# A mixture-of-experts loop: routing weights copied to every partition by DMA, and a later down projection

## The edit

- The routing matmul is gone. The routing weights are transposed in fp32, stored once to DRAM, and read back with each row repeated on all 128 partitions into a ring of four experts, two at a time. These loads share the queue of the expert weights: in an iteration the weights of a pair are issued first, then the routing weights, which wait until VectorE has used the old ones.
- Gate and up banks are fixed for each half: banks 4 and 5, banks 6 and 7.
- The down projection comes two half experts behind the gate and up projections in TensorE's order, where it came one behind.
- VectorE multiplies SiLU by the routing weight, makes the low part of the half before, and multiplies by up. The cast to fp16 is on ScalarE, right behind the SiLU in its order.
- Ahead of the experts, VectorE forms the routing weights before it works on the shared expert's hidden values.
- Semaphores of the earlier gate stage are merged into two counters with the same waits; that part of the diff is left out here.

```diff
@@ tiles @@
+        mask_rows = nc.dram_tensor("mask_rows", (E, T), F32).ap()
-        mask_hl = take(G * E).bitcast(F16).rearrange("p (g e) -> p g e", g=G)[0:GT]
-        maskT = take(T // 2).bitcast(F16)
+        maskT = take(T)[0:E]
-        act = take(2 * HT).rearrange("p (s t) -> p s t", s=2)
+        gated = take(2 * HT).rearrange("p (s t) -> p s t", s=2)
+        mask_ring = take(4 * T, 0).rearrange("p (s t) -> p s t", s=4)
...
@@ sync engine, DMA queue @@
+            def masks_of(pair, s):
+                sp.dma_start(mask_ring[:, 2 * s:2 * s + 2, :],
+                             mask_rows[pair, :].unsqueeze(0).broadcast_to([128, 2, T])).then_inc(ld_mask[s], 16)
+            sp.wait_ge(maskt_done, 1)
+            sp.wait_ge(maskt_act, 1)
+            sp.dma_start(mask_rows, maskT[:, :]).then_inc(mask_stored, 16)
+            sp.wait_ge(mask_stored, 16)
+            for s in range(2):
+                masks_of(slice(2 * s, 2 * s + 2), s)
             with sp.Fori(0, LOOPS) as it:
                 for s in range(2):
                     sp.wait_ge(wlo_done, it * 4 + 2 * s + 3)
                     sp.dma_start(stage[:, 2 * s:2 * s + 2, :],
                                  w_experts[:, bass.ds(it * 4 + 4 + 2 * s, 2), :]).then_inc(ld_stage[s], 16)
+                    sp.wait_ge(gated_done, it * 8 + 4 * s + 4)
+                    masks_of(bass.ds(it * 4 + 4 + 2 * s, 2), s)
...
@@ TensorE @@
+            def hidden(slot, hf, n, first=False):
+                if not first:
+                    pe.wait_ge(silu_done, n - 1)
+                into_hidden(bank[4 + 2 * hf], slot, 0, hf, gate_mm)
+                if not first:
+                    pe.wait_ge(gu_done, n - 1)
+                into_hidden(bank[5 + 2 * hf], slot, 256, hf, uproj_mm)
             def down(slot, hf, n, last=False):
                 pe.wait_ge(alo_done, n + 1)
-                s = hf
                 for m in range(DC):
                     w_at = slice(512 + m * 128, 512 + (m + 1) * 128)
                     for i, (w, x) in enumerate(((whi, ahi), (whi, alo), (wlo, ahi))):
-                        mm = pe.matmul(bank[2 * hf + m][:, 0:HT], w[:, slot, w_at], x[:, s, :],
+                        mm = pe.matmul(bank[2 * hf + m][:, 0:HT], w[:, slot, w_at], x[:, hf, :],
                                        start=False, stop=last and i == 2, skip_group_check=True)
                 mm.then_inc(down_mm, 1)
+            def clear(hf):
+                for m in range(DC):
+                    pe.matmul(bank[2 * hf + m][:, 0:HT], zero_w[:, :], half(xhi, 0, 0), start=True, stop=False,
+                              skip_group_check=True)
             pe.wait_ge(wlo_done, 1)
             pe.wait_ge(xlo_done, 2)
-            for i in range(4):
-                pe.matmul(bank[i][:, 0:HT], zero_w[:, :], half(xhi, 0, 0), start=True, stop=False, skip_group_check=True)
-            into_hidden(bank[4], 3, 0, 0, gate_mm)
-            into_hidden(bank[5], 3, 256, 0, uproj_mm)
+            clear(0)
+            hidden(3, 0, 0, first=True)
             pe.wait_ge(aff_done, 1)
-            into_hidden(bank[6], 3, 0, 1, gate_mm)
-            into_hidden(bank[7], 3, 256, 1, uproj_mm)
+            hidden(3, 1, 1, first=True)
+            pe.wait_ge(mask_done, 1)
+            for hf in range(2):
+                for g in range(4):
+                    mm = pe.transpose(bank[2 + hf][0:E, g * GT:(g + 1) * GT], rest[:, 4 * hf + g, :], ident[0:GT, 0:GT])
+                mm.then_inc(maskt_mm, 1)
+            pe.wait_ge(wlo_done, 2)
+            hidden(0, 0, 2)
             down(3, 0, 0)
-            pe.wait_ge(mask_done, 1)
-            pe.wait_ge(act_done, 1)
-            for g in range(G):
-                mm = pe.transpose(bank[4][:, g * 64:g * 64 + 64].bitcast(F16)[:, 0:GT], mask_hl[:, g, :], ident_h[0:GT, 0:GT])
-            mm.then_inc(maskt_mm, 1)
+            hidden(0, 1, 3)
             pe.wait_ge(maskt_done, 1)
-            def four_experts(it, last=False):
-                r = 0
-                for j in range(4):
+            pe.wait_ge(maskt_act, 1)
+            clear(1)
+            down(3, 1, 1)
+            def next_experts(it, count):
+                for j in range(count):
+                    e = (j + 1) % 4
+                    pe.wait_ge(wlo_done, it * 4 + (j + 3))
                     for hf in range(2):
-                        n = it * 8 + (2 * j + hf + 2)
-                        if hf == 0:
-                            pe.wait_ge(wlo_done, it * 4 + (j + 2))
-                        for kind in range(3):
-                            old = r - 4
-                            steps = n - (2 * j + hf) + old // 3
-                            pe.wait_ge((silu_done, gu_done, act_done)[old % 3], steps + 1)
-                            b = bank[4 + r % 4]
-                            if kind == 0:
-                                into_hidden(b, j, 0, hf, gate_mm)
-                            elif kind == 1:
-                                into_hidden(b, j, 256, hf, uproj_mm)
-                            else:
-                                e = it * 4 + j
-                                pe.matmul(b[:, 0:HT], expert_sel[:, bass.ds(e, 1)].broadcast_to([128, 128]),
-                                          maskT[:, hf * HT:(hf + 1) * HT], start=True, stop=True).then_inc(mask_mm, 1)
-                            r += 1
-                        down((j - 1 + hf) % 4, 1 - hf, n - 1, last=last and j == 3 and hf == 1)
+                        n = it * 8 + (2 * j + hf + 4)
+                        hidden(e, hf, n)
+                        down(j % 4, hf, n - 2)
             with pe.Fori(0, LOOPS) as it:
-                four_experts(it)
-            four_experts(LOOPS, last=True)
-            down(3, 1, 2 * E + 1, last=True)
+                next_experts(it, 4)
+            next_experts(LOOPS, 3)
+            for hf in range(2):
+                down(3, hf, 2 * E + hf, last=True)
...
@@ ScalarE @@
-            def silu(b, s, n):
+            def silu(hf, n):
                 a.wait_ge(gate_mm, n + 1)
-                a.activation(sg[:, s, :], b[:, 0:HT], ACT.Silu).then_inc(silu_done, 1)
-            silu(bank[4], 0, 0)
-            silu(bank[6], 1, 1)
+                a.activation(sg[:, hf, :], bank[4 + 2 * hf][:, 0:HT], ACT.Silu).then_inc(silu_done, 1)
+            def high(hf, n, first=False):
+                a.wait_ge(gu_done, n + 1)
+                if not first:
+                    a.wait_ge(down_mm, n - 1)
+                a.activation(ahi[:, hf, :], gu[:, hf, :], ACT.Copy).then_inc(ahi_done, 1)
+            silu(0, 0)
+            silu(1, 1)
+            a.wait_ge(maskt_mm, 2)
+            a.activation(maskT[:, HT:2 * HT], bank[3][0:E, 0:HT], ACT.Copy).then_inc(maskt_act, 1)
+            high(0, 0, first=True)
+            high(1, 1, first=True)
             def four_experts(it, last=False):
                 for j in range(4):
                     for hf in range(2):
                         n = it * 8 + (2 * j + hf + 2)
-                        r = 3 * (2 * j + hf)
                         a.wait_ge(gu_done, n - 1)
-                        silu(bank[4 + r % 4], hf, n)
+                        silu(hf, n)
+                        high(hf, n)
...
@@ VectorE @@
-            def hidden(up_bank, mask_bank, s, n):
-                d.wait_ge(silu_done, n + 1)
-                d.wait_ge(uproj_mm, n + 1)
-                d.tensor_tensor(gu[:, s, :], sg[:, s, :], up_bank[:, 0:HT], ALU.mult).then_inc(gu_done, 1)
-                d.wait_ge(gu_done, n + 1)
-                if mask_bank is None:
-                    d.tensor_copy(act[:, s, :], gu[:, s, :]).then_inc(act_done, 1)
-                else:
-                    d.wait_ge(mask_mm, n - 1)
-                    d.tensor_tensor(act[:, s, :], gu[:, s, :], mask_bank[:, 0:HT], ALU.mult).then_inc(act_done, 1)
-                    d.wait_ge(down_mm, n - 1)
-                d.wait_ge(act_done, n + 1)
-                d.tensor_copy(ahi[:, s, :], act[:, s, :]).then_inc(ahi_done, 1)
-                d.wait_ge(ahi_done, n + 1)
-                d.tensor_tensor(alo[:, s, :], act[:, s, :], ahi[:, s, :], ALU.subtract).then_inc(alo_done, 1)
-            hidden(bank[5], None, 0, 0)
             d.wait_ge(aff_done, 1)
             for g in range(G):
                 ins = d.max(top[:, g, :], aff[:, g, :])
@@ -1446,24 +1455,42 @@
             link(d.tensor_scalar(den[:, 1, :], den[:, 0, :], 1e-9, None, ALU.add))
             link(d.reciprocal(den[:, 2, :], den[:, 1, :]))
             link(d.tensor_tensor(rest[:, :, :], aff[:, :, :], rest[:, :, :], ALU.subtract))
-            link(d.tensor_tensor(rest[:, :, :], rest[:, :, :], den[:, 2, :].unsqueeze(2).broadcast_to([GT, G, E]), ALU.mult))
-            link(d.tensor_copy(mask_hl[:, :, 0:E], rest[:, :, :]))
-            d.tensor_tensor(mask_hl[:, :, E:2 * E], rest[:, :, :], mask_hl[:, :, 0:E], ALU.subtract).then_inc(mask_done, 1)
```

(107 more changed lines are left out.)

## The program it belongs to

```python
B, S, H, I, E, K = (2, 128, 256, 128, 64, 8)
logits = jnp.einsum('bsh,he->bse', hidden_states.astype(jnp.float32), router_w)
affinity = jax.nn.sigmoid(logits)
top_scores, top_idx = jax.lax.top_k(affinity, K)
top_w = top_scores / (jnp.sum(top_scores, axis=-1, keepdims=True) + 1e-09)
one_hot = jax.nn.one_hot(top_idx, E, dtype=top_w.dtype)
router_mask = jnp.einsum('bske,bsk->bse', one_hot, top_w).astype(hidden_states.dtype)
shared = jnp.einsum('bsi,ih->bsh', jax.nn.silu(hidden_states @ shared_gate_w) * (hidden_states @ shared_up_w), shared_down_w)
gate_out = jnp.einsum('bsh,ehi->bsei', hidden_states, expert_gate_k)
up_out = jnp.einsum('bsh,ehi->bsei', hidden_states, expert_up_k)
expert_act = jax.nn.silu(gate_out) * up_out
routed = jnp.einsum('bsei,eih->bsh', expert_act * router_mask[..., None], expert_down_k)
return shared + routed
```

## The kernel as it stood

| what | value |
|---|---|
| median time, 3 runs | 684.44 us |
| span of the profiled execution | 684.3 us |
| TensorE matmul busy | 556.4 us (81%) |
| VectorE busy | 488.6 us (71%) |
| ScalarE busy | 259.1 us (38%) |
| GpSimd busy | 239.5 us (35%) |
| first routed expert's gate matmuls begin | 174.27 us |
| TensorE busy, 240 to 340 us | 93.13 us |
| VectorE busy, 240 to 340 us | 78.84 us |
| ScalarE busy, 240 to 340 us | 28.73 us |

### One profiled run, no edit

How to read it: one execution, slowest core, us unless ns; L and a number is a source line. 1 busy time by engine, 2 the same in 40 slices (tenths; PEclk the granted TensorE clock), 3 DMA queues, 4 the chain that set the end, 5 groups by cost and what they waited for, 6 DMA issues and landing times.

```text
span 684.3 us, 11875 instructions
## 1 busy us (share of the span) xinstructions
PE 556.4 (81%) x4348; PEld 409.1 (60%) x4348; DVE 488.6 (71%) x956; ACT 259.1 (38%) x464; POOL 239.5 (35%) x165
## 2 busy tenths in 40 slices
PE   6899583287899999999999999999987886996425
PEld 5575372166566666666666666666665575864213
DVE  0546778945677777777777777777776688616977
ACT  2356754703122332223222232223223376631734
POOL 6423298720132233222332233322332594100700
PEclk9899855577799999999999999999998795555556
DMA  8420000010112212122121221212100000000000
GB/s 338 186 85 0 2 1 1 0 47 0 47 47 92 76 62 92 46 92 87 51 92 52 85 92 46 92 55 83 46 1 0 1 2 1 3 1 0 0 0 35
DMA packets 7915, 34.94 MB, mean 51 GB/s; under 512 B 1489, under 2 KB 2129, under 8 KB 7377
## 3 DMA queue, kind: packets, MB, share of 16 engines
q1 hardware_dynamic: 7888, 34.59, 15.0%
HBM read 33.98 MB, written 0.61 MB: 51 GB/s over the span
## 4 chain that ended last, share of the span: by engine, by line
PE 46%; DVE 41%; issue 6%; ACT 5%; DMA 1%; DVEq 1%; POOL 0%; SPq 0%; ACTq 0%
PE bank L695 15%; DVE arena L1433 11%; PE bank L706 9%; DVE arena L1435 5%; DVE arena L1424 5%; DVE arena L1430 4%; PE bank L553 2%; PE bank L534 2%; PE bank L673 2%; PE bank L790 2%; PE bank L773 1%; PE bank L525 1%; PE bank L520 1%; PE bank L850 1%; DVE arena L1626 1%
## 5 line engine op out<-in xcount | busy, mean ns | idle before, releaser
L695 PE MATMUL bank<-arena 128*128 128x296 f16 x1560 | 219.4, 291 | 0.8 <-DVE arena L1454 0.8
L447 POOL TENSOR_TENSOR arena<-stage,arena 128x768 f16<-128x768 f32 x64 | 105.6, 1652 | 261.3 <-ACT arena L1061 261.3
L695 PEld LDWEIGHTS bank<-arena 128*128 128x128 f16 x1560 | 153.4, 98 | 45.8 <-issue 1.0
L1078 ACT ACTIVATE arena<-bank 128x296 f32<-128x296 f32 x130 | 54.2, 417 | 252.1 <-PE bank L695 252.1
L706 PE MATMUL bank<-arena 128*128 128x296 f16 x780 | 121.5, 292 | 27.5 <-DVE arena L1435 27.5
L706 PEld LDWEIGHTS bank<-arena 128*128 128x128 f16 x780 | 71.5, 98 | 66.6 <-DVE arena L1435 47.7
L1433 DVE CAST arena<-arena 128x296 f16<-128x296 f32 x130 | 95.4, 734 | 13.3
L1424 DVE TENSOR_TENSOR arena<-arena,bank 128x296 f32<-128x296 f32 x130 | 59.9, 460 | 56.8 <-PE bank L695 51.1
L1430 DVE TENSOR_TENSOR arena<-arena,bank 128x296 f32<-128x296 f32 x128 | 59.2, 462 | 7.1
L1435 DVE TENSOR_TENSOR arena<-arena 128x296 f16<-128x296 f32 x130 | 60.8, 468 | 4.4
L1061 ACT ACTIVATE arena<-stage 128x768 f16<-128x768 f32 x64 | 53.2, 835 | 0.0
(11 more groups left out here) (279 smaller groups left out, 906.3 us busy)
## 6 DMA issues: line engine op xcount, KB each, us to landing
stage<-w_experts SPq DMA_DIRECT2D x32, 768.0 KB, 4.2
arena<-patches SPq DMA_DIRECT2D x3, 576.0 KB, 6.1
l1w<-l_w SPq DMA_DIRECT2D x1, 1536.0 KB, 15.2
wup<-w_up SPq DMA_DIRECT2D x1, 1024.0 KB, 8.5
wraw<-ffn_w SPq DMA_DIRECT2D x1, 1024.0 KB, 12.7
wup<-ffn_w SPq DMA_DIRECT2D x1, 1024.0 KB, 4.9
arena<-tok_w SPq DMA_DIRECT2D x3, 256.0 KB, 4.3
out<-h SPq DMA_DIRECT2D x2, 296.0 KB, 2.6
```

The lines of the kernel that those rows point to most:

```text
L447: pool.tensor_tensor(wlo[:, slot, :], w, whi[:, slot, :], ALU.subtract).then_inc(wlo_done, 1)
L695: mm = pe.matmul(dst[:, 0:HT], w[:, slot, w_at], half(x, k, hf), start=n == 0, stop=n == 5)
L1078: a.activation(sg[:, s, :], b[:, 0:HT], ACT.Silu).then_inc(silu_done, 1)
```

## A guess before measuring

TensorE bounds the loop before; after, a ScalarE-VectorE ring was to set the pace at 4.95 us an expert against 5.32. 684.4 - 24 (loop) + 1 (start) = 661 us, 8 times in 10 between 645 and 675.

## Measured

Change in run time: +5.5%.

The changed kernel took 722.39 us (median of 4 runs, 721.32 to 722.63) against 685.01 us for the kernel before in the same comparison (684.34 to 685.68). The ratio is 1.0546, with a 95% interval of 1.0522 to 1.0569: it is slower by 37 us. The forecast was 661 us.

What follows compares the result with a forecast made beforehand.

Steps and rivals of the forecast that it cites:

- TensorE alone would need 4.56 us an expert: Expert loop: 36 matmuls of 0.127 us each with no wait; TensorE alone would give a win of 49 us.
- a new ring of ScalarE and VectorE sets the pace: Expert loop: next SiLU waits behind this half's cast, which waits for three VectorE operations behind this half's SiLU; 4.95 us an expert.
- the 4.95 of the forecast's sum: Expert loop: twice about 2.11 us for a half's ring, plus 0.73 us for the weights' cast, per expert.
- the hand-overs between the two engines: Ring in the expert loop: 0.06 us from SiLU to VectorE's operations and 0.06 us from these to the cast.
- the ring's three VectorE operations take 0.46, 0.47 and 0.46 us: Ring in the expert loop: three VectorE operations, overlapping by 0.08 us each, take 1.23 us together in each half.
- the 24 us that the forecast won in the loop: Expert loop: 64 experts at 4.95 us in place of 5.32 us save 24 us.
- the ring's four changes of engine an expert cost 0.15 us more each (699 us): Expert loop, strongest way to be slower: an expert takes 5.55 us, kernel about 699 us; chance of slower 0.13.
- the start costs zero to 2 us: Ahead of the experts: storing and reloading routing weights costs some microseconds, but they are formed earlier; zero to 2 us lost.
- the loads of expert weights still have time: Expert loop: weight loads still have nearly two experts of time.

## Review

### Why the prediction was wrong

**The main cause.** Once an expert, in 63 of the 64, VectorE's multiplication of SiLU by the routing weight, whose two inputs both lie in SBUF, stands still while GpSimd forms the low part of the weights, from and to SBUF: 1.70 us in place of 0.47, as the traces show. That operation lies on a ring in which the next SiLU waits for a cast on ScalarE, which waits for VectorE, which waits for this SiLU; so the 1.23 us are paid in full: one expert took 6.04 us, and 4.81 where the stall was gone (5.32 in the kernel before). With GpSimd's work in the loop cut to 16 of 768 columns the kernel took 649.7 us in place of 722.4. With that work in full, and only the cast put back on VectorE, which opens the ring, it took 625.8 us. The kernel before took 685.0 us, so neither part alone makes the change slower: the loss needs both. The ring alone is not free, though, for it keeps an expert at 4.81 us where 4.53 is possible.

**That TensorE alone would need 4.56 us an expert.** Right. With the cast put back on VectorE, TensorE was busy in all of 100 us; the gate and up matmuls of one half of successive experts began at 332.28 and 336.81 us, 4.53 us apart. The forecast had counted 36 matmuls an expert, 0.127 us each and no wait, once the two routing matmuls are gone and the down projection comes a half later.

**That a new ring of ScalarE and VectorE sets the pace.** Right as a path, and its length with GpSimd's work cut to 16 columns was 4.81 us an expert against the 4.95 of the forecast's sum; the halves took 2.04 us (332.79 - 330.75) and 2.77. The 0.14 us lie mostly in the hand-overs between the two engines, from the end of one's operation to the start of the other's: there are four an expert, at 0.03 us each (the SiLU ends at 332.76 and the multiplication starts at 332.79; the multiplication by up ends at 334.01 and the cast starts at 334.04) where the forecast took 0.06. The SiLU's 0.40 us where 0.42 was taken, twice an expert, gives another 0.04. Over 64 experts the 0.14 us make 9 of the 11 us by which that kernel (649.7 us) came out under the 661 of the forecast.

**That the ring's three VectorE operations take 0.46, 0.47 and 0.46 us.** This is the step that failed, in the term for the multiplication by the routing weight. Its 0.46 us was read from operations of the old kernel with one input in PSUM; they took 452 to 465 ns in 258 cases, beside GpSimd too. The 0.47 us was read from the low part, the one operation of the old expert loop with both inputs in SBUF, and there it ran only after GpSimd had ended: its shortest and longest durations in 130 cases were 466 and 469 ns. The change takes the routing weight from PSUM into SBUF, and so puts an operation with two SBUF inputs right behind the weights' cast, which is what releases GpSimd. The term should have been 1.70 us once an expert. The same sum then gives 4.95 + 1.23 = 6.18 us, against 6.04 measured. In place of the 24 us that the forecast won in the loop, the loop became 42.6 us longer.

A warning stood in the old kernel's timeline, in a place that the forecast makes no use of:

```profile
335.92 1.64 POOL L447 TENSOR_TENSOR arena<-stage,arena 128x768 f16<-128x768 f32 x1 [3.67 <-ACT arena L1061]
...
336.02 0.46 DVE L1430 TENSOR_TENSOR arena<-arena,bank 128x296 f32<-128x296 f32 x1
...
336.58 1.15 DVE L1433 CAST arena<-arena 128x296 f16<-128x296 f32 x1
```

Here L1430 reads PSUM and takes its 0.46 us in the midst of GpSimd's instruction; the cast (L1433), from SBUF to SBUF, takes 1.15 us in place of 0.32 and ends at 337.73, just behind GpSimd (337.56). The new code takes this cast off VectorE, and the forecast has no term for a collision. But the stall did not go away with the cast: the multiplication by the routing weight took its place at a greater cost, 1.23 us where the cast lost about 0.8. The Trainium skill has the rule on the page "SBUF — State Buffer", section "SBUF: two separate sides": GpSimd and VectorE share one pair of SBUF ports, and of a GpSimd instruction and a VectorE operation that runs in a two-port mode, or that has two SBUF inputs while the GpSimd instruction reads SBUF, the one that starts first holds the pair for its whole length and the other fully blocks. The traces agree for two SBUF inputs: GpSimd reads SBUF here and started first, and the multiplication took 1.70 us in place of 0.47; with the SiLU written to PSUM, so that one input comes from there, it took 0.47 us during the same kind of GpSimd instruction. For the cast, with its one input, the rows show the stall but not the mode that it ran in.

**That it would be slower if the ring's four changes of engine an expert cost 0.15 us more each (699 us).** The kernel was slower, but not by this: the changes of engine cost 0.03 us each, less than the 0.06 that was estimated. The one way to be slower that the forecast described did not occur, and the one that did was not in it.

**That the start costs zero to 2 us.** It was 1.5 us shorter instead: VectorE's first routed multiplication began at 175.97 us where it was 177.51, though it waited 6.2 us for the routing weights to come back from DRAM.

**That the loads of expert weights still have time.** Right: in the loop of the changed kernel the only wait for a DMA that the trace shows was the one of 6.2 us for the first routing weights, and with the cast on VectorE, at 4.53 us an expert, it was likewise one of 6.3 us. The loads of routing weights share their queue and did no harm either: with 30 of the 32 left out, the kernel took 722.4 us as well.

No run tells why the stages behind the experts became 4.5 us shorter. In their first 20 us TensorE's granted clock was 0.77 in place of 0.66, and in the loop ahead TensorE had been busy 77 in place of 93 us of 100; that the one makes the other was not tested.

### What to carry to other kernels

When an operand moves from PSUM to SBUF, read again the duration of the VectorE operation that takes it: if GpSimd works at the same time, the operation may stand until GpSimd is through, and a duration read where GpSimd was idle says nothing of that. Look at the longest duration of a group beside its median (for the old kernel's cast 1909 against 318 ns), and ask of every VectorE operation behind an event that also releases GpSimd what it would cost to wait out the GpSimd instruction. An engine that is idle more than half of the time is not a free place for work: a cast put on ScalarE (busy 37 us of 100), right behind the SiLU that VectorE waits for, closed a ring, while the same cast on the far busier VectorE (92.5 us of 100) left TensorE as the limit.

### What the runs showed of the hardware

- The stall ended just behind GpSimd, for both lengths that occurred. Behind a GpSimd instruction of 1.64 us that began 0.26 us earlier, the multiplication took 1.70 us. For the last experts GpSimd's instruction takes 2.12 us (1024 columns), and there the multiplication took 2.12 and 2.19 us; the second pair is shown below. Behind the 0.21 us instruction it took 0.47 us.

```profile
555.93 2.12 POOL L471 TENSOR_TENSOR wup<-l1w,wraw 128x1024 f16<-128x1024 f32 x1 [4.62 <-ACT wraw L1120]
556.18 2.19 DVE L1484 TENSOR_TENSOR arena<-arena 128x296 f32<-128x296 f32 x1 [1.76 <-ACT arena L1094]
```

- GpSimd's instruction was not longer for a VectorE operation that began behind it: 1.64 us in each of 61 experts of the changed kernel. In the kernel with the cast on VectorE, GpSimd's first one in the loop took 1.75 us, and there VectorE's cast (177.05 to 177.37) had begun 0.06 us ahead of it (177.11). That the cast made it longer was not tested.
- After a stall an operation with two SBUF inputs ended 0.31 to 0.34 us behind GpSimd's end, less than its own 0.46 to 0.47 us. It did so in all 63 held-up multiplications of the changed kernel and in all 59 of the kernel with the cast on VectorE, whether it had begun 0.26 or 0.66 us behind GpSimd's start. Either a part of it is done before it stands still, or its start-up is hidden by the wait; which of the two is not shown.
- The kernel with the cast on VectorE varies more than the others, 620.64 to 629.75 us, with a mean granted clock from 0.855 in the shortest run to 0.840 in the longest. Only the shortest was traced, so where the clock was lower in the others is open.
